# Early fusion block: text normalised before the memsets, coarse image levels mixed in another order, one root moved off GpSimd

## The chip, the cores and the metric

The kernel runs on one core of a Trainium2 chip. The metric is the device time of one execution in microseconds (us). The engines are TensorE (PE in the rows, its weight loads PEld), VectorE (DVE), ScalarE (ACT), GpSimd (POOL) and SyncE (SP, which only issues transfers). Each works through its own list of instructions in order; they wait for each other by semaphores.

## The reference

Two pictures of 64 x 64 pixels become 256 tokens each, by three levels of patches; 128 text tokens are put behind them; an attention layer and a sparse feed-forward layer follow. Only the head matters here:

```python
outs = [_level(x, idx, W, b, p, GP) for idx, W, b, p in Ws]      # 256, 64 and 16 tokens of 64 features
n_tokens = outs[0].shape[1]
outs = [outs[0]] + [_interp_linear(o, n_tokens) for o in outs[1:]]  # the two coarse levels, interpolated to 256
y = jnp.concatenate(outs, axis=-1)
h = y @ Wf.T + bf
...
h = jnp.concatenate([h, txt], axis=1)
h = h + attention(layernorm(h))          # 12 heads of 16, 384 tokens a picture
h = h + feed_forward(layernorm(h))
```

`_level` gathers patches in the order of `idx`, puts 16 together and multiplies by `W`. The interpolation is a fixed linear map, so it can stand ahead of `Wf` or behind it. A layernorm needs 1 / sqrt(variance + eps) for each token.

## The kernel before

768 tokens (2 batches x 384) stand in 6 tiles of 128, in the order 2, 5 (the text), 0, 3 (the first image part, `gt` = 0), 1, 4 (the second). For each pair of tiles the head does: normalise (`normalised` on VectorE), turn on TensorE (`turn_input`), copy (`copy_input` on ScalarE), multiply by the weights of Q, K and V (`project_tile`), split Q and K in high and low parts (`high_parts` on ScalarE, `low_parts` on VectorE), and turn these for the attention (`stacks` on TensorE: three groups of four transposes to a tile, banks 5, 6 and 7). Groups 0 and 2 are copied by ScalarE (`stacks`, line 933), group 1 by VectorE (`middle_stack`, line 1123). Each group signals `stack_psum`; a bank is written again when its copy is done.

Every engine's list is written by hand. TensorE's begins: `project_text`, `coarse_levels`, `image_base(0)`, `turn_image(0)`, `image_pixels(0)`, `project_images`, `attention(0)`. The attention begins when all six tiles' stacks are copied, so what delays the head delays everything behind it.

The patches come by 42 indirect transfers that GpSimd issues one after another: 8 for level 1, 2 for level 2, 32 for level 0 (16 for each image part, `got0[0]` and `got0[1]`). Between them stand two roots, `rstd = var_eps ** -0.5`: that of the text after the second transfer and that of the first image part after number 28 of the 32 (`ROOT_FIRST`), where GpSimd waits until VectorE has the variance (`mv_ready`).

`coarse_levels` on TensorE waits until the text's stacks are all copied (bank 6 is used again), folds the pixel weights (`w0f`, lines 480 and 878), turns the gathered patches `own1` and `own2` (lines 484, 488), multiplies by the level weights (492, 497) and interpolates each level to 512 columns (501, 503). ScalarE adds the bias (882, into the start of `gelu`). `image_base` adds these to bank 3 through `Wf` (510, 515); `image_pixels` (526) adds level 0, and `image_norm` on VectorE reads the bank.

VectorE's list begins: statistics of the text, six memsets around the text's normalisation, four casts of constants, then `project(0, 0, 2)` (with both text tiles' middle stacks), the two patch copies of lines 1206 and 1208, the copies for the coarse levels, and `image_norm(0)`. The semaphore that a GpSimd or VectorE instruction waits for is written in the line ahead of it.

Of the kernel before, what the change touches and what calls it, by code (L numbers as in the profile page):

```python
# [66 lines left out]
ROOT_FIRST = 28  # L67
# [126 lines left out]
def early_fusion(nc, rows0, rows1, rows2, index, txt, first, later, experts, halves, second, out):  # L194
# [4 lines left out]
    with ExitStack() as ctx:  # L199
# [61 lines left out]
        level1 = sb("level1", [P, EMBED])  # L261
        level2 = sb("level2", [32, EMBED])

        levels = gelu[0:EMBED, 0:2, :].rearrange("p c n -> p (c n)").rearrange("p (l n) -> p l n", l=3)
# [8 lines left out]
        half = sb("half", [P, NT])  # L273
        x_a = sb("x_a", [P, TOK])
# [64 lines left out]
        mv_ready = sem("mv_ready")  # L339
        rstd_ready = sem("rstd_ready")  # L340
# [89 lines left out]
        def _(pool):  # L430
            pool.wait_ge(in_idx, 16)
# [39 lines left out]
        def _(pe):  # L471
            mm = nc.tensor.matmul

            def coarse_levels():
# [3 lines left out]
                pe.wait_ge(in_tok, 16)  # L478
                for b in range(B):
                    last = mm(psum[0:96, 6, b * D:(b + 1) * D], w0_sb[:, b, :], wf_sb[0:EMBED, 0, :], start=True, stop=True)  # L480
                last.then_inc(folded, 1)
                pe.wait_ge(apart, 1)
                for b in range(B):
                    last = nc.tensor.transpose(psum[0:96, 0, b * P:(b + 1) * P], own1[:, b].rearrange("p j c -> p (j c)"), eye)
                last.then_inc(pe_tok, 1)
                pe.wait_ge(apart, 2)
# [4 lines left out]
                for jh in range(2):  # L491
                    last = mm(psum[:, 2, 0:EMBED], turned1[:, jh].rearrange("p b g -> p (b g)"), w1_sb[:, jh, :],
                              start=jh == 0, stop=jh == 1)
                last.then_inc(pe_tok, 1)
                pe.wait_ge(ev_tok, 2)
                for jh in range(8):
                    last = mm(psum[0:32, 3, 0:EMBED], turned2[:, jh].rearrange("p b g -> p (b g)"), w2_sb[:, jh, :],
                              start=jh == 0, stop=jh == 7)
                last.then_inc(pe_tok, 1)
                pe.wait_ge(ev_tok, 3)  # L500
                mm(psum[0:EMBED, 4, :], level1[:], interp1, start=True, stop=True).then_inc(pe_tok, 1)
                pe.wait_ge(ev_tok, 4)
                mm(psum[0:EMBED, 5, :], level2[:], interp2, start=True, stop=True).then_inc(pe_tok, 1)
                pe.wait_ge(ev_level, 2)

            def image_base(gt):
# [4 lines left out]
                for b in range(B):  # L511
                    n = 2 * b + gt
# [11 lines left out]
            def image_pixels(gt):  # L524
                pe.wait_ge(ev_level, 3 + gt)
# [30 lines left out]
            def turn_input(t):  # L556
# [3 lines left out]
                if t >= 4:  # L560
                    pe.wait_ge(ev_level, 4)
# [22 lines left out]
            def project_text():  # L584
# [3 lines left out]
                project_tile(0, 1)  # L588
                stacks(0, 0)
# [241 lines left out]
            pe.wait_ge(in_qkv, 16)  # L831
            project_text()
# [41 lines left out]
        def _(act):  # L874
            def coarse_levels():

                act.wait_ge(folded, 1)
                act.activation(w0f[:], psum[0:96, 6, 0:B * D].rearrange("p (b d) -> p b d", b=B), ACT.Copy)
                act.wait_ge(in_tok, 16)
                for lv in range(1, 3):  # L880
# [502 lines left out]
```

## Time and profile before

| | |
|---|---|
| time, median of 3 runs | 354.26 us (353.68 to 355.04) |
| time of the profiled execution | 353.87 us |
| its span, first to last instruction | 352.1 us (1.77 us lie around it) |
| mean granted TensorE clock | 0.821 of full speed |
| TensorE busy | 264.1 us, 75% |
| VectorE, ScalarE, GpSimd busy | 152.7, 127.6, 53.2 us |

Busy shares are means over the whole kernel. The change is in the first 80 us, so this stretch has to be read for itself: in order of time, with the wait ahead of each instruction in square brackets.

### The profile page before, as it was taken

How to read it: one execution, taken by the hardware profiler on the slowest of the kernel's cores; microseconds unless marked ns; L12 is line 12 of the kernel's file. 1: busy time of each engine (PE TensorE's matmuls, PEld its weight loads, DVE VectorE, ACT ScalarE, POOL GpSimd, SP SyncE). 2: the span in 40 equal slices, each digit the busy share in tenths (PEclk: the TensorE clock that was granted, in tenths of full speed). 3: DMA queues.
4: the chain of work that ended last, by engine and by line, in shares of the span. 5: the costliest groups of instructions: out<-in, count | busy, mean ns of one | idle time of the engine just before them, and what ended most of it. 6: DMA issues, size and time to landing. Idle time of an engine off the chain costs nothing.

```text
span 352.1 us, 3618 instructions
## 1 busy us (share of the span) xinstructions
PE 264.1 (75%) x1292; PEld 152.2 (43%) x1292; DVE 152.7 (43%) x340; ACT 127.6 (36%) x338; POOL 53.2 (15%) x65
## 2 busy tenths in 40 slices
PE   0572003969978999889749979979987879988995
PEld 0451002336745443334337463344865547433343
DVE  4520010021237987651254975263446363666123
ACT  1120001102323076668332325132550143666861
POOL 5777770021000000000010100000001121100000
PEclk9995555555689999999955688598999687999999
DMA  7100620000002000000000000000000000000001
GB/s 272 41 2 2 225 71 0 0 1 3 0 1 69 1 1 3 1 1 3 0 3 0 1 0 0 2 0 0 0 3 1 1 2 1 1 3 1 3 11 56
DMA packets 3601, 6.89 MB, mean 20 GB/s; under 512 B 1584, under 2 KB 2784, under 8 KB 3456
## 3 DMA queue, kind: packets, MB, share of 16 engines
q1 hardware_dynamic: 2240, 6.37, 5.0%
q0 software_dynamic: 1344, 0.30, 1.0%
q8 instruction: 10, 0.16, 0.2%
q14 instruction: 7, 0.06, 0.1%
HBM read 6.00 MB, written 0.59 MB: 19 GB/s over the span
## 4 chain that ended last, share of the span: by engine, by line
PE 59%; DVE 15%; ACT 9%; another core or an unknown queue 8%; issue 7%; POOL 1%; DMA 1%; SPq 0%; DVEq 0%
PE psum L764 7%; DVE neg_max L1168 7%; PE psum L754 6%; PE psum L634 5%; PE psum L732 5%; PE psum L628 4%; PE psum L551 4%; PE psum L702 3%; ACT prob L997 3%; PE psum L703 3%; PE psum L679 2%; PE psum L582 2%; PE psum L581 2%; PE psum L530 2%
## 5 line engine op out<-in xcount | busy, mean ns | idle before, releaser
L1168 DVE TENSOR_REDUCE neg_max<-psum 128x2 f32<-128x768 f32 x72 | 67.6, 956 | 37.2 <-PE psum L732 36.7
L997 ACT ACTIVATE prob<-psum 128x384 f32<-128x384 f32 x144 | 62.0, 493 | 23.5 <-PE psum L754 23.3
L754 PE MATMUL psum<-q_t,k_t 49*128 49x384 f32 x144 | 39.3, 436 | 4.8 <-ACT prob L997 4.7
L434 POOL DMA_INDIRECT gat<-rows,ix x42 | 40.2, 958 | 14.5 <-issue 12.3
L732 PE MATMUL psum<-k_t,q_t 48*128 48x384 f32 x144 | 33.0, 417 | 8.9 <-DVE neg_max L1168 5.6
L754 PEld LDWEIGHTS psum<-q_t,k_t 49*128 49x128 f32 x144 | 18.1, 186 | 33.8 <-ACT prob L997 24.7
L764 PE MATMUL psum<-prob,v_sb 128*32 128x384 f32 x288 | 30.3, 497 | 2.2 <-ACT out_t L1011 1.3
L441 POOL TENSOR_TENSOR rstd<-var_eps,half 128x3 f32<-128x3 f32 (+1 forms) x7 | 5.7, 814 | 142.0 <-DVE var_eps L1083 142.0
L732 PEld LDWEIGHTS psum<-k_t,q_t 48*128 48x128 f32 x144 | 15.6, 194 | 20.0 <-DVE neg_max L1168 11.0
L1123 DVE CAST q_t<-psum 128x256 fp32r<-128x256 f32 x12 | 5.0, 421 | 39.7 <-remote 25.9
L530 PE MATMUL psum<-first_sb,xn 128*128 128x128 f32 x12 | 4.7, 398 | 21.9 <-DVE xn L1097 16.8
L480 PE MATMUL psum<-later_sb 64*96 64x192 f32 x4 | 1.6, 544 | 25.0 <-ACT k_t L933 25.0
L634 PE MATMUL psum<-fc_sb,gelu 128*128 128x192 f32 x72 | 17.6, 410 | 2.0 <-DVE neg_max L1168 2.0
L933 ACT ACTIVATE k_t<-psum 128x512 fp32r<-128x512 f32 x12 | 7.4, 616 | 29.3 <-remote 26.9
L460 POOL TENSOR_TENSOR att<-att,xn 128x192 f32<-128x192 f32 x6 | 3.5, 591 | 91.7 <-ACT att L1015 91.7
L634 PEld LDWEIGHTS psum<-fc_sb,gelu 128*128 128x128 f32 x72 | 15.2, 238 | 4.1 <-DVE neg_max L1168 4.1
L948 ACT ACTIVATE nat_q<-psum 128x192 fp32r<-128x192 f32 x24 | 6.6, 328 | 25.0 <-PE psum L582 18.8
L628 PE MATMUL psum<-later_sb,first_sb 128*128 128x256 f32 x46 | 15.7, 455 | 0.0
L551 PE MATMUL psum<-first_sb,nat_q 128*128 128x128 f32 x72 | 12.2, 305 | 4.5 <-DVE k_t L1123 2.9
L702 PE MATMUL psum<-x_a,experts_sb 128*128 128x384 f32 x24 | 13.1, 636 | 3.0 <-ACT x_b L903 1.8
L1135 DVE TENSOR_TENSOR nat_q<-psum,nat_q 128x192 fp32r<-128x192 f32 x12 | 4.3, 356 | 24.1 <-ACT nat_k L948 18.0
L551 PE MATMUL psum<-first_sb,nat_k 128*128 128x128 f32 x72 | 11.3, 297 | 4.4 <-ACT k_t L933 4.4
(158 smaller groups left out, 395.9 us busy)
## 6 DMA issues: line engine op xcount, KB each, us to landing
later_sb<-later SPq DMA_DIRECT2D x1, 1642.0 KB
experts_sb<-experts SPq DMA_DIRECT2D x1, 966.0 KB
fc_sb<-halves SPq DMA_DIRECT2D x1, 768.0 KB
gelu<-halves SPq DMA_DIRECT2D x1, 768.0 KB
gat<-rows,ix POOLq DMA_INDIRECT x42
first_sb<-first SPq DMA_DIRECT2D x1, 640.0 KB, 4.0
first_sb<-second SPq DMA_DIRECT2D x1, 576.0 KB, 3.6
out<-att SPq DMA_DIRECT2D x6, 96.0 KB, 1.6
```

The source lines that it names most:

```text
L434: nc.gpsimd.indirect_dma_start(out=dst, out_offset=None, in_=rows, in_offset=bass.IndirectOffsetOnAxis(ap=index, axis=0)).then_inc(done, 16)
L530: nc.tensor.transpose(psum[:, bank, 0:P], src[:, t, 0:P], eye)
L551: last = nc.tensor.transpose(psum[:, 5 + u, i * P:(i + 1) * P], nat[:, t % 2, 2 * pair:2 * pair + 2, :], eye)
L628: mm(psum[:, bank, 0:256], eye, later_sb[:, 0:256], start=True, stop=True)
L634: last = mm(psum[:, bank, 0:D], gelu[:, c, t * P:(t + 1) * P], fc2_sb[:, c, :], start=c == 0, stop=c == MT - 1)
L702: mm(psum[:, 4 + n % 2, 0:SEQ], fc1_a[:, f * P:(f + 1) * P], x_a[:, tok], start=True, stop=False)
L703: mm(psum[:, 4 + n % 2, 0:SEQ], fc1_b[:, f * P:(f + 1) * P], x_b[:, tok], start=False, stop=True).then_inc(fc1_done, 1)
L732: mm(psum[:, bank_of[layer]["S", pair, qt] + a, 0:SEQ], q_t[rows, p, b * SEQ + qt * P:b * SEQ + (qt + 1) * P], k_t[rows, p, b * SEQ:(b + 1 ...
L754: mm(psum[:, 4 + n % SCORES, 0:SEQ], k_t[rows, p, b * SEQ + kt * P:b * SEQ + (kt + 1) * P], q_t[rows, p, b * SEQ:(b + 1) * SEQ], start=Tru ...
L764: last = mm(psum[VS * hl:VS * (hl + 1), 7, 0:SEQ], v_sb[:, TB * b + kt, h0 + hl, :], prob[:, (g * GROUP + hl) % PROBS, kt, :], start=kt == ...
L997: act.activation(prob[:, head % PROBS, i, :], psum[:, 4 + n % SCORES, 0:SEQ], ACT.Exp, scale=float(HD) ** -0.5).then_inc(exp_ready, 1)
L1168: dve.tensor_reduce(neg_max[:, g % 3, i, 2 * half_of:2 * half_of + 2], psum[:, bank:bank + 2, 0:SEQ], AX_X, ALU.max, negate=True).then_inc ...
```

## The change

Seven edits in the head; the rest is renumbering.

1. VectorE first clears `nat_q` and `nat_k`, then takes the text's statistics and normalises it; all of `v_sb` is cleared behind that. The rows of ones in `x_b` and `att_b` are written by GpSimd ahead of its transfers, and TensorE waits for them at its start.
2. The fold of the pixel weights is a function of its own, ahead of the text's stacks, in bank 4.
3. `coarse_levels` waits for the high and low parts only, no longer for the copies of the stacks.
4. The level products are made transposed (64 features on the partitions); their bias is added by ScalarE; both are then multiplied by `Wf`, and the interpolation is the product in `image_base`. The two 512-column products and their copies are gone.
5. The copy `turned2` is ScalarE's, no longer VectorE's.
6. Four casts of constants stand behind the coarse levels' last copy on VectorE.
7. The first image part's root: ScalarE takes a square root, VectorE a reciprocal and one Newton step of four instructions. GpSimd no longer stops at transfer 28.

```diff
 pool:
+    pool.memset(x_b[D2:D2 + 1, :], 1.0).then_inc(ones_ready, 1)
+    pool.wait_ge(ones_ready, 1)
+    pool.memset(att_b[D2:D2 + 1, :], 1.0).then_inc(ones_ready, 1)
+    pool.wait_ge(ones_ready, 2)
     pool.wait_ge(in_idx, 16)
...
-                if j == ROOT_FIRST:
-                    root(1, slice(0, NT, TB))
 pe, coarse_levels:
-                for done, n in ((high_ready, 4), (low_ready, 2), (stack_ready, 4), (stack_ready_v, 2)):
+                for done, n in ((high_ready, 4), (low_ready, 2)):
                     pe.wait_ge(done, n)
-                    last = mm(psum[:, 2, 0:EMBED], turned1[:, jh].rearrange("p b g -> p (b g)"), w1_sb[:, jh, :],
+                    mm(psum[0:EMBED, 2, 0:P], w1_sb[:, jh, :], turned1[:, jh].rearrange("p b g -> p (b g)"),
...
-                mm(psum[0:EMBED, 4, :], level1[:], interp1, start=True, stop=True).then_inc(pe_tok, 1)
-                pe.wait_ge(ev_tok, 4)
-                mm(psum[0:EMBED, 5, :], level2[:], interp2, start=True, stop=True).then_inc(pe_tok, 1)
-                pe.wait_ge(ev_level, 2)
+                pe.wait_ge(ev_level, 3)
+                mm(psum[:, 0, 0:D], level1_t[:], wf_sb[0:EMBED, 1, :], start=True, stop=True)
+                mm(psum[0:32, 1, 0:D], level2_t[:], wf_sb[0:EMBED, 2, :], start=True, stop=True).then_inc(pe_tok, 1)
+                pe.wait_ge(ev_tok, 2)
+                pe.wait_ge(ev_level, 4)
 pe, image_base:
-                    for lv in range(1, 3):
-                        mm(at, levels[:, lv - 1, n * P:(n + 1) * P], wf_sb[0:EMBED, lv, :], start=False, stop=False)
+                    mm(at, interp1[:, tok], level1[:], start=False, stop=False)
+                    mm(at, interp2[:, tok], level2[:], start=False, stop=False)
 pe, project_text:
                 project_tile(0, 1)
+                fold_pixels()
                 stacks(0, 0)
 act:
+            def spread_of_image():
+                act.wait_ge(mv_ready, 2)
+                act.activation(std[:], var_eps[:, 0:NT:TB], ACT.Sqrt).then_inc(std_ready, 1)
...
                 high_parts(0, 1)
+                copy_folded()
                 stacks(0, 0)
...
             turned_image(0)
+            spread_of_image()
             project_images()
 dve, image_norm:
+                if gt == 0:
+                    root_of_image()
...
+            def root_of_image():
+                y, v = rstd[:, 0:NT:TB], var_eps[:, 0:NT:TB]
+                dve.wait_ge(std_ready, 1)
+                link(dve.reciprocal(y, std[:]))
+                link(dve.tensor_tensor(square[:], y, y, ALU.mult))
+                link(dve.tensor_tensor(square[:], square[:], v, ALU.mult))
+                link(dve.tensor_scalar(square[:], square[:], -0.5, 1.5, ALU.mult, ALU.add))
+                link(dve.tensor_tensor(y, y, square[:], ALU.mult))
 dve, list:
+            dve.memset(nat_q[:], 0.0)
+            dve.memset(nat_k[:], 1.0).then_inc(consts_ready, 1)
             dve.wait_ge(in_txt, 16)
             moments(hid, 1e-5, range(2, NT, TB))
-            dve.memset(x_b[D2:D2 + 1, :], 1.0)
-            dve.memset(att_b[D2:D2 + 1, :], 1.0)
-            dve.memset(nat_q[:], 0.0)
-            dve.memset(nat_k[:], 1.0).then_inc(consts_ready, 1)
-            dve.memset(v_sb[:, 0:TB], 0.0)
             normalised(0, hid, xn, xn_ready, range(2, NT, TB))
-            dve.memset(v_sb[:, TB:NT], 0.0).then_inc(v_zeroed, 1)
+            dve.memset(v_sb[:], 0.0).then_inc(v_zeroed, 1)
...
-            dve.wait_ge(pe_tok, 2)
-            dve.tensor_copy(turned2[:], psum[0:96, 1, 0:B * P].rearrange(...)).then_inc(ev_tok, 1)
```

TensorE, before, from the last product of the second text tile (L582) to the first image part's pixels (L526); nat_q and nat_k are what the text's stacks turn, own the gathered patches:

```order
L582 MATMUL psum<-first_sb,x_b 128x384
L551 MATMUL psum<-first_sb,nat_q 128x128 x6
L551 MATMUL psum<-first_sb,nat_k 128x128 x6
L551 MATMUL psum<-first_sb,nat_q 128x128 x6
L551 MATMUL psum<-first_sb,nat_k 128x128 x6
L480 MATMUL psum<-later_sb 96x192 x2
L484 MATMUL psum<-first_sb,own 96x128 x2
L488 MATMUL psum<-first_sb,own 96x128 x2
L492 MATMUL psum<-later_sb,turned 128x64 x2
L497 MATMUL psum<-later_sb,turned 32x64 x8
L501 MATMUL psum<-later_sb,level 64x512
L503 MATMUL psum<-later_sb,level 64x512
```

The same place on TensorE after the change (L485 is the fold, L558 the stacks):

```order
L589 MATMUL psum<-first_sb,x_b 128x384
L485 MATMUL psum<-later_sb 96x192 x2
L558 MATMUL psum<-first_sb,nat_q 128x128 x6
L558 MATMUL psum<-first_sb,nat_k 128x128 x6
L558 MATMUL psum<-first_sb,nat_q 128x128 x6
L558 MATMUL psum<-first_sb,nat_k 128x128 x6
L494 MATMUL psum<-first_sb,own 96x128 x2
L496 MATMUL psum<-first_sb,own 96x128 x2
L500 MATMUL psum<-turned,later_sb 64x128 x2
L504 MATMUL psum<-turned,later_sb 64x32 x8
L508 MATMUL psum<-later_sb,level_t 128x192
L509 MATMUL psum<-later_sb,level_t 32x192
```

The fold moved ahead of the 24 text transposes, and two products with 192 columns stand where two with 512 stood.

GpSimd, before, its transfers and roots:

```order
L434 DMA gat<-rows,ix 128x24 x2
L441 ISA
L441 TENSOR_TENSOR rstd<-var_eps,half 128x2
L434 DMA gat<-rows,ix 128x24 x6
L434 DMA gat<-rows,ix 128x96 x2
L434 DMA gat<-rows,ix 128x6 x29
L441 TENSOR_TENSOR rstd<-var_eps,half 128x2
L434 DMA gat<-rows,ix 128x6 x3
```

And after:

```order
L435 MEMSET x_b 1x768
L437 MEMSET att_b 1x768
L442 DMA gat<-rows,ix 128x24 x2
L449 ISA
L449 TENSOR_TENSOR rstd<-var_eps,half 128x2
L442 DMA gat<-rows,ix 128x24 x6
L442 DMA gat<-rows,ix 128x96 x2
L442 DMA gat<-rows,ix 128x6 x32
```

The last three transfers follow the others at once, and two memsets stand ahead of the first.

ScalarE after the change, from the fold's copy to the first image part's copies (before, the stacks' copies were followed by w0f, two copies of 64x512 and turned):

```order
L886 ACTIVATE w0f<-psum 96x384
L951 ACTIVATE q_t<-psum 128x4x128
L951 ACTIVATE k_t<-psum 128x4x128
L951 ACTIVATE q_t<-psum 128x4x128
L951 ACTIVATE k_t<-psum 128x4x128
L891 ACTIVATE turned<-psum 96x256
L894 ACTIVATE level_t<-psum,later_sb 64x128
L895 ACTIVATE level_t<-psum,later_sb 64x32
L897 ACTIVATE level<-psum 32x192
L905 ACTIVATE turned<-psum 96x128
L901 ACT_TABLE_LOAD
L901 ACTIVATE std<-var_eps 128x2
```

A table load and a square root came in behind the image copy; another table load stands ahead of the first exponential of the attention.

## Rows read from the trace of the kernel before

**Rows 1.** Windows by stage: busy us of each engine (instructions), granted clock, DMA.
```profile
22.40:58.20 35.80, 3.60 (x20) 2.46 (x18) 2.47 (x8) 2.27 (x4) 22.71 (x25) 0.55 0.24 74
58.20:77.80 19.60, 15.86 (x45) 8.35 (x45) 3.18 (x12) 2.12 (x4) 1.04 (x2) 0.50 0.00 0
```

**Rows 2.** Timeline, VectorE and TensorE, start of the text.
```profile
4.14 0.62 DVE L1089 BATCH_NORM_STATS2 stats<-hid 128x6 f32<-128x192 f32 x2 [3.28 <-DMA hid<-txt]
...
5.08 0.17 DVE L1083 TENSOR_SCALAR var_eps<-mv 128x2 f32<-128x2 f32 x1
5.46 0.70 DVE L1188 MEMSET x_b<- 1x768 f32 x1 [0.21 <-issue]
...
7.33 1.34 DVE L1190 MEMSET nat_q<- 128x1536 f32 x1 [0.37 <-issue]
...
11.40 0.48 DVE L1097 TENSOR_SCALAR xn<-hid,mv,rstd 128x192 f32<-128x192 f32 x2
...
11.75 0.45 PE L530 MATMUL psum<-first_sb,xn 128*128 128x128 f32 x1 [11.75 <-DVE xn L1097]
```

**Rows 3.** Timeline, GpSimd: text root, last transfers, the image root.
```profile
5.33 0.73 POOL L441 TENSOR_TENSOR rstd<-var_eps,half 128x2 f32<-128x2 f32 x1 [0.27 <-DVE var_eps L1083]
...
51.48 0.95 POOL L434 DMA_INDIRECT gat<-rows,ix  x1 [0.31 <-issue]
76.56 0.73 POOL L441 TENSOR_TENSOR rstd<-var_eps,half 128x2 f32<-128x2 f32 x1 [24.13 <-DVE var_eps L1083]
```

**Rows 4.** Timeline, the text's last stack transposes (TensorE) and their copies (ScalarE, VectorE).
```profile
32.13 1.11 PE L551 MATMUL psum<-first_sb,nat_k 128*128 128x128 f32 x4 [4.35 <-ACT k_t L933]
...
22.25 0.63 ACT L933 ACTIVATE q_t<-psum 128x512 fp32r<-128x512 f32 x1
57.44 0.60 ACT L933 ACTIVATE k_t<-psum 128x512 fp32r<-128x512 f32 x1 [18.29 <-remote]
...
49.74 0.42 DVE L1123 CAST q_t<-psum 128x256 fp32r<-128x256 f32 x1 [23.13 <-remote]
50.58 0.26 DVE L1208 COPY own<-gat 128x192 f32<-128x192 f32 x1
```

**Rows 5.** Timeline, TensorE, ScalarE, VectorE: the coarse levels and the first image part.
```profile
58.24 1.56 PE L480 MATMUL psum<-later_sb 64*96 64x192 f32 x4 [25.00 <-ACT k_t L933]
59.74 0.66 PE L484 MATMUL psum<-first_sb,own 128*96 128x128 f32 x2
60.91 1.11 PE L492 MATMUL psum<-later_sb,turned 96*128 96x64 f32 x4
61.95 1.92 PE L497 MATMUL psum<-later_sb,turned 96*32 96x64 f32 x16
68.43 1.65 PE L510 MATMUL psum<-later_sb 65*128 65x384 f32 x2 [0.77 <-ACT gelu L882]
70.01 2.92 PE L515 MATMUL psum<-later_sb,gelu 64*128 64x192 f32 x8
72.86 0.45 PE L521 MATMUL psum<-first_sb,gat 128*96 128x128 f32 x1
...
73.35 0.27 ACT L887 ACTIVATE turned<-psum 96x128 f32<-96x128 f32 x1 [4.97 <-PE psum L521]
...
75.36 0.63 DVE L1071 BATCH_NORM_STATS2 stats<-psum 128x6 f32<-128x192 f32 x2 [11.24 <-PE psum L526]
76.38 0.55 DVE L1074 COPY hid<-psum 128x384 f32<-128x384 f32 x1
77.40 0.67 DVE L1097 TENSOR_SCALAR xn<-hid,mv,rstd 128x192 f32<-128x192 f32 x2 [0.47 <-POOL rstd L441]
```

**Rows 6.** Timeline, ScalarE's table load, the second image part's turn, the attention's first exponential.
```profile
0.72 1.28 ACT L894 ACT_TABLE_LOAD   x1 [0.72 <-PEq L1377]
...
94.14 0.27 PE L521 MATMUL psum<-first_sb,gat 128*96 128x128 f32 x1
...
123.44 0.87 ACT L997 ACTIVATE prob<-psum 128x384 f32<-128x384 f32 x2 [3.48 <-PE psum L754]
```

More of the change, by code:

```diff
@@ L66 @@
 LN3_STEP = STEPS + 1
-ROOT_FIRST = 28
 MLP = 4 * D
@@ L260, in early_fusion @@
         turned2 = sb("turned2", [96, 8, B, 16])
-        level1 = sb("level1", [P, EMBED])
-        level2 = sb("level2", [32, EMBED])
-        levels = gelu[0:EMBED, 0:2, :].rearrange("p c n -> p (c n)").rearrange("p (l n) -> p l n", l=3)
+        level1_t = sb("level1_t", [EMBED, P])
+        level2_t = sb("level2_t", [EMBED, 32])
+        level1 = sb("level1", [P, D])
+        level2 = sb("level2", [32, D])
         fc2_b = gelu[:, 4:MT, :].rearrange("p c n -> p (c n)").rearrange("p (c d) -> p c d", c=KC)
@@ L273, in early_fusion @@
         half = sb("half", [P, NT])
+        std = sb("std", [P, B])
+        square = sb("square", [P, B])
         x_a = sb("x_a", [P, TOK])
@@ L339, in early_fusion @@
         mv_ready = sem("mv_ready")
+        ones_ready = sem("ones_ready")
+        std_ready = sem("std_ready")
         rstd_ready = sem("rstd_ready")
@@ L472, in _, with fold_pixels @@
             mm = nc.tensor.matmul
+            def fold_pixels():
+                pe.wait_ge(in_tok, 16)
+                pe.wait_ge(turned, 2)
+                for b in range(B):
+                    last = mm(psum[0:96, 4, b * D:(b + 1) * D], w0_sb[:, b, :], wf_sb[0:EMBED, 0, :], start=True, stop=True)
+                last.then_inc(folded, 1)
             def coarse_levels():
-                for done, n in ((high_ready, 4), (low_ready, 2), (stack_ready, 4), (stack_ready_v, 2)):
+                for done, n in ((high_ready, 4), (low_ready, 2)):
                     pe.wait_ge(done, n)
-                pe.wait_ge(in_tok, 16)
+                pe.wait_ge(apart, 2)
                 for b in range(B):
[L480 to L486, printed above, removed]
+                    nc.tensor.transpose(psum[0:96, 0, b * P:(b + 1) * P], own1[:, b].rearrange("p j c -> p (j c)"), eye)
                 for b in range(B):
@@ L874, in _, with copy_folded @@
         def _(act):
+            def copy_folded():
+                act.wait_ge(folded, 1)
+                act.activation(w0f[:], psum[0:96, 4, 0:B * D].rearrange("p (b d) -> p b d", b=B), ACT.Copy)
             def coarse_levels():
[L877 to L880, printed above, removed]
-                    act.wait_ge(pe_tok, 4 + lv)
-                    act.activation(levels[:, lv - 1, :], psum[0:EMBED, 3 + lv, :], ACT.Identity,
-                                   bias=tok_bias_sb[:, lv:lv + 1]).then_inc(ev_level, 1)
+                act.wait_ge(pe_tok, 1)
+                act.activation(turned2[:], psum[0:96, 1, 0:B * P].rearrange("p (b j g) -> p j b g", b=B, j=8),
+                               ACT.Copy).then_inc(ev_level, 1)
+                act.wait_ge(pe_tok, 2)
+                act.activation(level1_t[:], psum[0:EMBED, 2, 0:P], ACT.Identity, bias=tok_bias_sb[:, 1:2]).then_inc(ev_level, 1)
+                act.activation(level2_t[:], psum[0:EMBED, 4, 0:32], ACT.Identity, bias=tok_bias_sb[:, 2:3]).then_inc(ev_level, 1)
+                act.wait_ge(pe_tok, 3)
+                act.activation(level2[:], psum[0:32, 1, 0:D], ACT.Copy).then_inc(ev_level, 1)
+            def spread_of_image():
+                act.wait_ge(mv_ready, 2)
+                act.activation(std[:], var_eps[:, 0:NT:TB], ACT.Sqrt).then_inc(std_ready, 1)
             def turned_image(gt):
@@ L1075, in image_norm @@
                 dve.wait_ge(image_copied, gt + 1)
-                normalised(1 + gt, hid, xn, xn_ready, tiles)
+                if gt == 0:
+                    root_of_image()
+                normalised(gt, hid, xn, xn_ready, tiles)
+            def root_of_image():
[6 more added lines that the diff above has]
+                link(dve.tensor_tensor(y, y, square[:], ALU.mult))
             def settle(eps, tiles):
@@ L1106, in second_norm @@
                 tiles = range(b * TB, (b + 1) * TB)
-                normalised(3 + 2 * b, hid, xn, xn_ready, tiles)
+                normalised(2 + 2 * b, hid, xn, xn_ready, tiles)
                 dve.wait_ge(xn_ready, NT + (b + 1) * TB)
@@ L1298, in _ @@
             choose(0)
-            normalised(6, xn, y0, y_ready, range(TB, NT))
+            normalised(5, xn, y0, y_ready, range(TB, NT))
             expert_input(0, 0)
```

32 lines of the change are left out of this document (13 added, 19 removed).

## Prediction, made before the changed kernel was run

> **What bounds the kernel now.** I read the page's table of slices first: over the whole kernel TensorE is busy three quarters of the span, but early on there are some slices in which it hardly works. So I cut the head into windows. From 22.4 to 58.2 us, 35.8 us, TensorE is busy 3.60 us, VectorE 2.47, ScalarE 2.27; only GpSimd works, 22.7 us of transfers [rows 1]. From 58.2 to 77.8 TensorE is busy 15.86 of 19.6 us at a granted clock of 0.50, which is 1.2 GHz [rows 1]: that stage is the coarse levels and the first image part, one chain of products and copies.
>
> What does the head wait for in the empty window? In the timeline, TensorE starts the last group of the second text tile's transposes at 32.13 us, right behind the copy that frees the bank. But the copies that wait for the transposes come late: the first tile's first copy starts at 22.25, the second tile's middle copy at 49.74, its last copy at 57.44, 25 us after its transposes were started, and what released it is "remote", that is, the trace names no instruction [rows 4]. Six groups of transposes are released between 22.25 and 57.44, 7.0 us apart in the mean. The fold waits for the last of these copies and starts at 58.24 [rows 5]. VectorE's copies of the patches stand behind the middle copy and run at 50.58 [rows 4].
>
> I don't know what this delay is. What the rows show is that it lies in the stretch in which GpSimd issues its transfers one after another, 1.26 us apart (0.95 and 0.31 ahead of it), the last before the image root at 51.48 [rows 3], and that it is gone 6 us after that one. TensorE ran the text's first turn at 11.75 [rows 2] beside such transfers without it. What the change is worth hangs on what this delay does.
>
> **The change part by part.** *The text's start.* The variance is there at 5.25 and GpSimd's root ends at 6.06 [rows 2, 3], but VectorE is then in its memsets and normalises at 11.40; TensorE starts 0.35 later [rows 2]. With the memsets of `nat_q` and `nat_k` ahead of the text's arrival (1.34 us each, over before the text arrives at 4.14 [rows 2]) it normalises at about 6.1 and TensorE starts at 6.46: 5.3 us sooner. The ones on GpSimd have no row there; the nearest is VectorE's 0.70 for the same 1x768 [rows 2], and 0.73 is GpSimd's root over two columns [rows 3]. I take 0.7 each, done before the index list has arrived; nothing waits longer then. At four times that, transfers and the text's root would be some 3 us later. The rest of `v_sb`'s memset is covered, since VectorE waits for the first product anyway.
>
> *The fold,* 1.56 us [rows 5], goes ahead of the text's stacks, where it delays them by as much. So the stacks start 5.3 - 1.56 = 3.7 us sooner than now.
>
> *The coarse levels,* counted from the release of the text's last copy (57.44 now). Now 17.92 us pass to the statistics at 75.36 [rows 5]. After: two pairs of turns, 0.66 and about 0.43 more, 1.1; the two copies side by side, at the 0.42 of a 256-column one [rows 4], with hand-offs 0.5; level 1, 1.11, and level 2, 1.92 [rows 5] (weights and moving operand change places; I keep the rows' times); two ScalarE copies, 0.27 for one of 128 columns [rows 5], together 0.5; two products of 192 columns, four passes at 2.92/8 [rows 5], 1.5; a copy of 192 columns, between 0.27 and 0.42, 0.4 with hand-off; then from the base's first product to the statistics as now, 75.36 - 68.43 = 6.93 [rows 5]. Sum 13.96, a gain of 3.96 us. Out of the path are the fold and the two 512-column products with their copies. If the own turns were already run when the last copy is released, 1.1 more.
>
> *The root.* Now the normalisation starts at 77.40 behind GpSimd's 0.73 [rows 3, 5]. After, ScalarE's square root (0.27 as the copy above) lies beside VectorE's copy of `hid`, which ends at 76.93 [rows 5]. Then five chained instructions of two columns; the nearest is 0.17 for one such [rows 2], with a hand-off of 0.04, 1.05 together: normalised at 78.03, a loss of 0.63 us. Should each cost no more than half of that the loss is nothing; at 0.3 each it is 1.1.
>
> *GpSimd's three last transfers* now go at 52.7 to 55.3 and no longer behind the root. Nothing waits for them: the second part's turn is at 94.14 [rows 6]. But if the delay lasts as long as transfers go, it lasts 3 x 1.26 = 3.8 us longer.
>
> *The casts* moved on VectorE lie beside TensorE's image base. *Two table loads* are new on ScalarE, 1.28 each by the one at the start [rows 6]. The order puts the first behind the image copy, which ends at 73.62 [rows 5]; it would end at 74.9, ahead of the variance at 76.5. The second stands ahead of the first exponential, before which ScalarE idles 3.48 us [rows 6]. I count both as nothing; uncovered they cost 2.56. The Trainium skill (ScalarE: Activation LUTs, Table sets: the hidden batching unit) counts a switch between exp and sqrt as two loads and advises against mixing them; by that rule the sum would be 2.56 worse; that a load comes when the set changes agrees with this kernel's one row of it, whether it is covered no row shows.
>
> *When is the last copy released?* This is the open term. If the delay goes with the text's own work, the release moves with its start: 3.7 us sooner. If it ends with the transfers, 3.8 us later. The rows don't say which; TensorE also has more to do in the stretch. I take the middle, 57.44 as now.
>
> **The sum.** -3.96 + 0.63 = -3.3 us against the profiled execution's own 353.87 us (span 352.1 and 1.77 around it): 350.6. That execution lies 0.39 below the median of 354.26, within the spread of its three runs, so I carry nothing over. By the bounds of the release it is 346.9 to 354.4, the likeliest case's own range.
>
> **The rivals.** *The delay goes away.* Were the text's stacks copied as promptly as the later tiles' are, the first part would wait for its own transfers only, and the second part's turn could follow the last transfer (issued by 56.2) instead of standing at 94.14: some 37 us less, 317. For it: with a start 3.7 us sooner some of the stacks are over before 22.25, up to where the copies are prompt now [rows 4]. Against: the coarse turns and products then fall into the stretch themselves. If only part of it goes, or if this stage is granted the full clock, 334 to 345.
>
> *Nothing to speak of.* The release moves to 61.2 with the transfers: 354.4. With the table loads on the path and the release as now: 353.2.
>
> *Slower: each signal of TensorE in that stretch costs 7 us.* The fold's signal now stands there, and ScalarE's copy of it is ahead of the text's copies in its list; behind that, the turned patches' signal. Two more at 7.0 are 14 us, against 5.3 for the sooner start and 3.3 for the shorter chain: 353.87 + 5.4 = 359.3. For it speaks that the wait was 7.0 us a group, with four transposes in each; against it, that it ended soon after the transfers. It decides from a release later than 57.44 + 3.3 + 1.8 = 62.5.
>
> **How the numbers follow.** A measurement of this kernel can tell about 0.5% from no change, 1.8 us: faster is below 352.5, slower above 356.0. The likeliest case has 0.50, 0.37 of it below 352.5. The delay gone, or a good part of it, 0.17. Nothing, 0.17, of which 0.04 is above 356. The slower one 0.16. Together faster 0.54, same 0.26, slower 0.20. For eight in ten I go from 334, which leaves out the delay gone altogether, to 357, which leaves out half of the slower case.
>
> **What would show it.** TensorE's first turn at 6.5 and not 11.75; the last text copy (k_t) between 53.7 and 61.2, released by "remote" as now; from it to the statistics about 14.0 instead of 17.9 us; the five small instructions in 1.05 us, with the table load ended before the variance; the last transfer issued at 55.3. I am wrong if the last text copy starts before 30 us or after 62.5, if the coarse products themselves wait for "remote", or if ScalarE's square root starts later than 0.1 us behind the variance.

## The result, and the profile after

The change makes the kernel 1.8% faster: 350.70 us (median of 10) against 356.32 (median of 10 of the kernel before, beside it), ratio 0.982, 95% interval 0.977 to 0.987. A second measurement, e5 below, gave 0.984 (0.978 to 0.990). The forecast was 350.6. Executions of one kernel spread by up to 15 us with the clock that TensorE was granted (the changed one took 342.60 us at a mean of 0.855 and 357.81 at 0.808), so the ratios compare the executions near the fastest of each kernel, and a profile is that of one execution alone.

The head of the timeline after the change, GpSimd, VectorE and TensorE:

```profile
0.73 0.73 POOL L435 MEMSET x_b<- 1x768 f32 x1 [0.29 <-POOLq L1399]
...
1.52 0.73 POOL L437 MEMSET att_b<- 1x768 f32 x1
...
5.89 0.72 POOL L449 TENSOR_TENSOR rstd<-var_eps,half 128x2 f32<-128x2 f32 x1
6.66 0.67 DVE L1129 TENSOR_SCALAR xn<-hid,mv,rstd 128x192 f32<-128x192 f32 x2 [1.49 <-POOL rstd L449]
...
7.18 0.45 PE L537 MATMUL psum<-first_sb,xn 128*128 128x128 f32 x1 [7.18 <-DVE xn L1129]
...
16.73 1.59 PE L485 MATMUL psum<-later_sb 64*96 64x192 f32 x4
```

TensorE starts 4.6 us sooner than in [rows 2]. From the last text copy to the first image part, the same profile shows:

```profile
48.71 0.64 PE L496 MATMUL psum<-first_sb,own 128*96 128x128 f32 x2
...
55.66 0.94 POOL L442 DMA_INDIRECT gat<-rows,ix  x1 [0.30 <-issue]
58.25 0.60 ACT L951 ACTIVATE k_t<-psum 128x512 fp32r<-128x512 f32 x1 [21.11 <-remote]
63.15 0.38 ACT L891 ACTIVATE turned<-psum 96x256 f32<-96x256 f32 x1 [4.30 <-remote]
63.15 0.42 DVE L1232 COPY turned<-psum 96x256 f32<-96x256 f32 x1 [15.01 <-remote]
...
69.30 1.62 PE L517 MATMUL psum<-later_sb 65*128 65x384 f32 x2 [0.50 <-DVE level L1234]
...
74.29 0.45 PE L528 MATMUL psum<-first_sb,gat 128*96 128x128 f32 x1
...
75.06 1.28 ACT L901 ACT_TABLE_LOAD   x1
...
76.86 0.63 DVE L1091 BATCH_NORM_STATS2 stats<-psum 128x6 f32<-128x192 f32 x2 [6.97 <-PE psum L533]
...
77.81 0.17 DVE L1115 TENSOR_SCALAR var_eps<-mv 128x2 f32<-128x2 f32 x1
...
78.01 0.20 ACT L901 ACTIVATE std<-var_eps 128x2 f32<-128x2 f32 x1 [1.66 <-DVE var_eps L1115]
78.47 0.17 DVE L1104 RECIPROCAL rstd<-std 128x2 f32<-128x2 f32 x1
...
79.46 0.67 DVE L1129 TENSOR_SCALAR xn<-hid,mv,rstd 128x192 f32<-128x192 f32 x2
```

The 4.6 us have gone: the last text copy waits for "remote" as in [rows 4], until 58.25, and then the turned patches wait for "remote" too, until 63.15, though the last of their transposes was started at 48.71. The first image part is normalised at 79.46, 2.06 us later than in [rows 5]. Yet the second part and the attention come sooner (the last two rows are ScalarE's second table load and its first exponential):

```profile
93.46 0.63 DVE L1091 BATCH_NORM_STATS2 stats<-psum 128x6 f32<-128x192 f32 x2 [0.33 <-PE psum L533]
...
106.81 8.50 DVE L1200 TENSOR_REDUCE neg_max<-psum 128x2 f32<-128x768 f32 x9
...
115.39 1.28 ACT L1016 ACT_TABLE_LOAD   x1
118.86 0.87 ACT L1016 ACTIVATE prob<-psum 128x384 f32<-128x384 f32 x2 [2.19 <-PE psum L762]
```

In the kernel before, in its first profile, the second part's statistics and the attention's first reduction stand at 96.41 and 111.42. The difference of the two spans, 352.1 - 345.9 = 6.2 us, is made up of +1.50 up to the first part's statistics (75.36 to 76.86), -4.45 from there to the second part's (21.05 to 16.60) and -3.25 behind (255.69 to 252.44). So the gain lies in stages that the change doesn't touch, but for the root of the first part, which costs 0.56 there. That asks for experiments on two things: the delay called "remote", and which edit pays.

### The profile page after: what moved, and what is told of

Read it like the earlier page. It is cut to its first block, busy times and chain, and to the rows that moved or that the text cites. A ratio compares the mean times of both kernels' runs of the same rounds, so it can differ in the third digit from the quotient of the medians.

```text
span 345.9 us, 3625 instructions
## 1 busy us (share of the span) xinstructions
PE 256.0 (74%) x1292; PEld 148.3 (43%) x1292; DVE 151.4 (44%) x340; ACT 130.2 (38%) x343; POOL 53.8 (16%) x66
## 4 chain that ended last, share of the span: by engine, by line
PE 61%; DVE 14%; another core or an unknown queue 8%; ACT 8%; issue 6%; POOL 2%; DMA 0%; POOLq 0%; DVEq 0%
PE psum L772 7%; DVE neg_max L1200 7%; PE psum L762 6%; PE psum L642 5%; PE psum L558 5%; PE psum L740 5%; PE psum L636 4%; PE psum L710 3%; ACT prob L1016 3%; PE psum L711 3%; PE psum L588 2%; PE psum L589 2%; PE psum L687 2%; PE psum L537 2%
## 5 line engine op out<-in xcount | busy, mean ns | idle before, releaser
L449 POOL TENSOR_TENSOR rstd<-var_eps,half 128x3 f32<-128x3 f32 (+1 forms) x6 | 5.0, 834 | 136.7 <-DVE var_eps L1115 136.6
L1155 DVE CAST q_t<-psum 128x256 fp32r<-128x256 f32 x12 | 5.0, 420 | 38.9 <-issue 23.1
L642 PE MATMUL psum<-fc_sb,gelu 128*128 128x192 f32 x72 | 18.3, 421 | 1.6 <-DVE neg_max L1200 1.5
L642 PEld LDWEIGHTS psum<-fc_sb,gelu 128*128 128x128 f32 x72 | 16.2, 251 | 4.0 <-DVE neg_max L1200 4.0
L558 PE MATMUL psum<-first_sb,nat_q 128*128 128x128 f32 x72 | 12.1, 303 | 3.6 <-DVE k_t L1155 2.1
L558 PE MATMUL psum<-first_sb,nat_k 128*128 128x128 f32 x72 | 11.4, 298 | 4.4 <-issue 4.4
L943 ACT ACTIVATE gelu<-psum 128x384 f32<-128x384 f32 x12 | 5.9, 490 | 19.9 <-PE psum L711 19.9
```

What stands on the lines that cost most here:

```text
L558: last = nc.tensor.transpose(psum[:, 5 + u, i * P:(i + 1) * P], nat[:, t % 2, 2 * pair:2 * pair + 2, :], eye)
L642: last = mm(psum[:, bank, 0:D], gelu[:, c, t * P:(t + 1) * P], fc2_sb[:, c, :], start=c == 0, stop=c == MT - 1)
```

## The experiments

Theory 1: the delay belongs to the stretch of GpSimd's indirect transfers and ends with them. Its rival, theory 2: it belongs to the text's own work and moves with its start. A third came up on the way. The table gives, for each profile, the start of the text's normalisation, of its last copy (`k_t`, second tile), of the first copy of turned patches, of the two image parts' statistics, all from the timelines, and the ratio to the kernel before.

| kernel | text xn | last k_t | turned | stats 1 | stats 2 | span | ratio (95%) |
|---|---|---|---|---|---|---|---|
| before | 11.40 | 57.44 | 60.44 | 75.36 | 96.41 | 352.1 | |
| before again, e12 | 11.20 | 57.96 | 60.96 | 73.55 | 95.25 | 351.8 | |
| changed | 6.66 | 58.25 | 63.15 | 76.86 | 93.46 | 345.9 | 0.982 (0.977 to 0.987) |
| changed again, e4 | 6.88 | 47.85 | 59.05 | 73.83 | 91.11 | 348.0 | |
| changed again, e5 | 6.80 | 40.94 | 52.12 | 73.87 | 91.27 | 345.0 | 0.984 (0.978 to 0.990) |
| e6, edit 1 alone | 6.59 | 42.77 | 57.47 | 72.77 | 89.21 | 353.6 | 0.983 (0.977 to 0.989) |
| e7, edits 2 to 7 | 11.42 | 62.43 | 63.33 | 77.06 | 94.55 | 355.3 | 1.002 (0.996 to 1.008) |
| e8, edits 1 to 6 | 6.58 | 56.04 | 58.85 | 72.57 | 88.37 | 344.5 | 0.986 (0.981 to 0.991) |
| e3, 8 transposes more | 6.66 | 59.47 | 62.97 | 76.69 | 93.13 | 342.5 | 1.012 (0.997 to 1.027) |
| e9, fewer signals | 6.74 | 46.67 | 57.38 | 73.54 | 97.14 | 358.0 | 0.985 (0.966 to 1.004) |
| e10, more signals | 6.60 | 41.83 | 52.33 | 73.37 | 90.15 | 346.8 | 0.983 (0.968 to 0.997) |
| e1, no indirect transfer | 6.10 | 22.02 | 23.47 | 35.23 | 52.52 | 309.5 | 0.882 (0.870 to 0.894) |
| e2, 26 of 42 | 6.60 | 37.74 | 40.58 | 54.30 | 71.14 | 324.3 | 0.928 (0.913 to 0.943) |
| e11, 16 held back | 6.64 | 37.77 | 40.59 | 54.31 | 73.30 | 331.8 | 0.959 (0.948 to 0.970) |

**The transfers (e1, e2).** In e1 all 42 indirect transfers are replaced by four plain ones from SyncE, in e2 the last 16 by one. Both leave out the gathering by index for these patches, so that they compute with patches in another order.

```diff
 e2 (the wait for these transfers, on TensorE, is left out here):
-            for j in range(32):
+            for j in range(16):
                 gather(gat0[:, j, :], rows0, ix0[:, j:j + 1], got0[j // GP])
 sp:
+            sp.dma_start(gat0[:, 16:32, :], rows0[2048:4096, :].rearrange("(p j) c -> p j c", j=16)).then_inc(got0[1], 16)
```

> The changed kernel with all 42 indirect transfers replaced by four plain ones that SyncE issues (the patches then come in their natural order, so the output is another one). Theory 1, the late signals of TensorE go with GpSimd's indirect transfers: the text's last copy starts before 25 us, the first image part's statistics before 45 (76.9 now), and the time falls by 30 to 45 us, to about 305 to 320. Theory 2, the late signals come from TensorE's own work (transposes, the clock) and the transfers only happen to lie beside them: the last copy stays near 58 us and the time within 3 us of the changed kernel's.

> The changed kernel with the last 16 of the 42 indirect transfers (the second image part's) replaced by one plain transfer, in natural order, so the output is another one. Theory 1: GpSimd's transfers end at about 36 us instead of 56.6, the text's last copy starts between 36 and 45 us, and the time falls by 13 to 21 us, to about 330 to 338. Theory 2: last copy near 58, time unchanged within 3 us.

Timeline of e1, ScalarE's last text copy and the turned patches, then VectorE's statistics:

```profile
22.02 0.60 ACT L950 ACTIVATE k_t<-psum 128x512 fp32r<-128x512 f32 x1 [0.28 <-PE psum L557]
23.47 0.38 ACT L890 ACTIVATE turned<-psum 96x256 f32<-96x256 f32 x1 [0.85 <-PE psum L495]
...
35.23 0.63 DVE L1090 BATCH_NORM_STATS2 stats<-psum 128x6 f32<-128x192 f32 x2 [6.97 <-PE psum L532]
```

And of e2, GpSimd's last transfer and ScalarE's copies:

```profile
35.70 0.94 POOL L443 DMA_INDIRECT gat<-rows,ix  x1 [0.30 <-issue]
...
37.74 0.60 ACT L952 ACTIVATE k_t<-psum 128x512 fp32r<-128x512 f32 x1 [12.01 <-remote]
40.58 0.38 ACT L892 ACTIVATE turned<-psum 96x256 f32<-96x256 f32 x1 [2.24 <-remote]
```

Without indirect transfers "remote" is gone: each copy names its product and comes at once, and the kernel takes 308.98 us. With 26 of them, the turned patches, the last copy that waits for "remote" ahead of the statistics, come 4.9 us behind the start of the last transfer; the kernel takes 326.20 us, less than the 330 to 338 expected. The delay comes with these transfers and ends with them; on that theory 1 stands. What in them makes it, GpSimd's issuing or their packets, these two runs don't tell apart. The bulk loads of weights aren't it: in e5 the DMA engines are busy with them at 40 to 45 us (share 0.98) and hardly at 25 to 35 and 50 to 55 (0.06 to 0.09), while copies wait for "remote" from 24 to 63 us. From the turned patches to the statistics it is 13.7 us in e2 as in the first profile of the change; in e1, part of it at full clock, 11.8.

**More work, fewer signals, more signals (e3, e9, e10).** Is it a price per TensorE instruction or per signal? Three edits of the changed kernel:

```diff
 e3:
...
                 fold_pixels()
+                for n in range(8):
+                    nc.tensor.transpose(psum[:, 3, 0:P], eye, eye)
 e9, text tiles alone, stacks:
-                    last.then_inc(stack_psum, 1)
+                    if u == 2: last.then_inc(stack_psum, 3)
 e10, text tiles alone, stacks, second transpose of four:
+                    last.then_inc(spare, 1)
```

> The changed kernel with 8 more transposes on TensorE between the fold and the text's stacks, into a bank that nothing reads. If the signals drain at a rate by instruction of TensorE (24 transposes took 39 us in the changed kernel, 1.6 us each), the text's copies are released 13 us later each and the time grows by 5 to 13 us. If they only wait for a time or for the end of the transfers, the last copy stays between 57 and 60 us and the time grows by no more than 2 us.

> The changed kernel with one signal of TensorE for a text tile's stacks in place of three (two in the stretch, not six); the transposes are the same. Theory 3 (in the stretch TensorE's signals come out one behind another, 2.8 to 11.3 us apart, so each that is raised there costs): the text's last copy before 30 us (41 to 58 in the changed kernel), the turned patches at 33 to 42 (52 to 63), though the two signals of the level products then fall into the stretch too; statistics of the first part at 69 to 72 (74 to 77), 0.985 to 0.995 of the changed kernel, 0.968 to 0.978 of before. Theory 1 (everything that is late comes when the transfers end): turned patches 52 to 63 and the statistics 74 to 77 as now, 0.98 to 0.985 of before.

> The changed kernel with six more signals of TensorE in the text's stacks, to a semaphore that nobody waits for; no more transposes. Theory 3: six more signals at 2.8 to 11.3 us each fill the stretch up to its end, so the turned patches come at 63 to 72, after the last transfer (52 to 63 in the changed kernel), the statistics at 76 to 85; 1.01 to 1.03 of the changed kernel. Theory 1, by which eight more transposes had cost nothing: turned patches 52 to 63, statistics 74 to 77, 0.98 to 0.985 of before.

Timeline of e3, ScalarE's text copies:

```profile
22.35 0.60 ACT L953 ACTIVATE q_t<-psum 128x512 fp32r<-128x512 f32 x1 [6.13 <-remote]
30.78 0.60 ACT L953 ACTIVATE k_t<-psum 128x512 fp32r<-128x512 f32 x1 [7.83 <-remote]
37.77 0.60 ACT L953 ACTIVATE q_t<-psum 128x512 fp32r<-128x512 f32 x1 [6.39 <-issue]
59.47 0.60 ACT L953 ACTIVATE k_t<-psum 128x512 fp32r<-128x512 f32 x1 [21.10 <-remote]
```

The same of e5, which is the changed kernel itself; the last two rows are the turned patches and the copy of a level:

```profile
16.97 0.60 ACT L951 ACTIVATE q_t<-psum 128x512 fp32r<-128x512 f32 x1 [1.11 <-PE psum L558]
24.05 0.60 ACT L951 ACTIVATE k_t<-psum 128x512 fp32r<-128x512 f32 x1 [6.48 <-remote]
26.89 0.60 ACT L951 ACTIVATE q_t<-psum 128x512 fp32r<-128x512 f32 x1 [2.24 <-PE psum L558]
40.94 0.60 ACT L951 ACTIVATE k_t<-psum 128x512 fp32r<-128x512 f32 x1 [13.45 <-remote]
52.12 0.38 ACT L891 ACTIVATE turned<-psum 96x256 f32<-96x256 f32 x1 [10.59 <-remote]
63.43 0.36 ACT L894 ACTIVATE level_t<-psum,later_sb 64x128 f32<-64x128 f32 x1 [10.93 <-remote]
```

Of e9, with one signal a tile:

```profile
46.18 0.60 ACT L955 ACTIVATE q_t<-psum 128x512 fp32r<-128x512 f32 x1 [22.01 <-issue]
46.67 0.59 ACT L955 ACTIVATE k_t<-psum 128x512 fp32r<-128x512 f32 x1
57.38 0.38 ACT L895 ACTIVATE turned<-psum 96x256 f32<-96x256 f32 x1 [10.11 <-remote]
```

Theory 3, a price per signal, falls: with two signals for the text's stacks in place of six the second tile is copied at 46.18, no sooner than its last group in e5 (40.94), and its statistics are at 73.54; with six more signals they are at 73.37. The Trainium skill (TensorE: Matmul & The Clock Gate, "The cost: per-tile semaphore tail") gives 26.3 ns for each increment where every small packed product signals; that six more cost nothing to be seen agrees, while waits of 10 to 20 us are not of that kind.

A price per transpose is not settled. Beside e5, the first copy of e3 is 5.4 us later (22.35 for 16.97) and its last 18.5; beside the changed kernel's first profile it is 3.0 (19.40 there) and 1.2, and its first statistics, at 76.69, lie within those of the change's three profiles (73.83 to 76.86). So these places don't show that more work of TensorE makes the copies later. Its time is 1.012 of before, which can't be told from no change, but its interval (0.997 to 1.027) lies above the changed kernel's (0.977 to 0.987); its profile is of its fastest execution (344.30 us, the median of four is 353.47). That eight more transposes cost nothing, as the expectation of e10 has it, is therefore not shown either.

**Which edit pays (e4 to e8).** e4 and e5 are the changed kernel again.

> The changed kernel once more, for a second profile. In the first, TensorE's granted clock rose at 84.8 us, in the profile of before at 94.1. If the gain came from that sooner rise, and its place varies from run to run, this profile's rise is elsewhere and its time moves with it by about half of the difference. The chain up to the first image part's normalisation, 79.5 us, stays within 1 us.

> The changed kernel again, beside the kernel before on the chip of these runs, where one look gave 349.83 us against a median of 350.64. If the 1.8% of the first comparison is the change's own: 0.978 to 0.987 of before. If it came with the chip or with the moment: 0.99 to 1.0.

The gain is the change's own: e5 came out at 0.984. In e4 the clock rose at 83.2 us and the first image part was normalised at 76.43, 3.0 us sooner than in the first profile and not within 1 us of it; yet its time is 349.83 us for 347.68. So neither place decides the time by itself.

e6 is the kernel before with edit 1, e7 the changed kernel without edit 1, e8 the changed kernel without edit 7 (the rest of these edits, as listed in the section on the change, is left out here):

```diff
 e6 = before with this, e7 = changed with this taken back:
+            dve.memset(nat_q[:], 0.0)
+            dve.memset(nat_k[:], 1.0).then_inc(consts_ready, 1)
             dve.wait_ge(in_txt, 16)
...
 e8 = changed with this, and without ScalarE's and VectorE's root:
                 gather(gat0[:, j, :], rows0, ix0[:, j:j + 1], got0[j // GP])
+                if j == 28:
+                    root(1, slice(0, NT, TB))
```

> Edit 1 alone on the kernel before: the text normalised ahead of the memsets, ones on GpSimd. Theory 1 (what is late ends with the indirect transfers, which start 0.7 us later and are as many): TensorE's first turn at 7.2 us, but the release of the text's last copy and the first part's statistics within 1.5 us of before, ratio 0.998 to 1.004. Theory 2 (the delay goes with the text's own work): all of it about 4.5 us sooner, ratio 0.987.

> Edits 2 to 7 without edit 1: the text is normalised behind the memsets as before, all else is as in the changed kernel. Theory 1: first turn at 11.7 us and yet turned patches and statistics within 1.5 us of the changed kernel (59 to 63 and 73 to 77), the same time as the changed kernel within 0.5%. Theory 2: these stages 4 to 5 us later than in the changed kernel, 1.3% slower than it.

> Edits 1 to 6 without edit 7: the first image part's root is GpSimd's again, behind transfer 29 of 32, so the first 29 run through and three wait for the variance. Theory 1: the stretch ends 3.8 us sooner, turned patches at 55 to 59, statistics 3 to 4 us sooner than in the changed kernel; three transfers at 75 to 80 us may then hold up signals for some us there; 0.990 to 1.0 of the changed kernel. Theory 2: as the changed kernel up to the statistics, and 0.4 us more or less behind them for the root's place.

By the ratios edit 1 alone gives the whole gain, 0.983, and the other six alone give none, 1.002. The ratio of e6 rests on two executions; the median of all its six is 351.21 us, for 352.42 of the kernel before, at a mean clock of 0.820 for 0.825. An estimate that allows for the clock (least squares over the executions of e5 to e8 and of the kernel before beside them, 3.3 us of span for each 0.01 of mean granted clock) puts e5 2.7 us, e6 4.7 and e8 4.3 below the kernel before and e7 1.9 above it, each give or take 0.8. So edit 1 pays, and edits 2 to 7 seem to cost some 2 us rather than bring something. How much of the gain comes by the clock, this doesn't separate: for e9 and e10, which are the changed kernel but for the signals, the same estimate leaves 0.3 and 0.4, give or take 0.9.

Here theory 1's numbers failed and theory 2's size was met, but not in the place that it names. Timeline of e6, the text's last copy, the fold's copy and the first turned patches:

```profile
42.77 0.60 ACT L939 ACTIVATE k_t<-psum 128x512 fp32r<-128x512 f32 x1 [15.53 <-remote]
...
53.97 0.49 ACT L884 ACTIVATE w0f<-psum 96x384 f32<-96x384 f32 x1 [10.60 <-remote]
57.47 0.42 DVE L1212 COPY turned<-psum 96x256 f32<-96x256 f32 x1 [23.20 <-remote]
```

The last copy is early, but the fold's copy and the turned patches wait for "remote", so that the first part's statistics are 0.8 to 2.6 us sooner than in the two profiles of before. The second part's are 6.0 to 7.2 sooner. In e7 the places are those of theory 1 (turned patches at 63.33, statistics at 77.06), while the time, 1.8% behind e5, is that of theory 2.

e8, where GpSimd stops at transfer 29 again, has its turned patches at 58.85 and its statistics 1.3 to 4.3 us sooner than the changed kernel's three profiles, as theory 1 says, though these three differ by 3.0 among themselves; in the ratio nothing of it is seen (0.986).

**The kernel before again (e12).**

> The kernel before, a second look. In its first profile the first image part's statistics start at 75.36 us, the granted clock goes to full at 94.1 and the second part's statistics start at 96.41, 21.05 us behind the first's; in the kernels with edit 1 it is 15.8 to 17.4 us with the clock up by 79.5 to 84.8. If the slow clock in the first image part belongs to the kernel before: rise at 90 to 97, second part's statistics 95 to 97. If it was chance in that one execution: rise at 82 to 87, second part's statistics at 92 to 93, and then only the 1.5 to 2.8 us up to the first part's statistics can be edit 1's.

Timeline of e12, VectorE:

```profile
60.96 0.42 DVE L1210 COPY turned<-psum 96x256 f32<-96x256 f32 x1 [5.43 <-PE psum L484]
...
73.55 0.63 DVE L1071 BATCH_NORM_STATS2 stats<-psum 128x6 f32<-128x192 f32 x2 [8.91 <-PE psum L526]
...
95.25 0.63 DVE L1071 BATCH_NORM_STATS2 stats<-psum 128x6 f32<-128x192 f32 x2 [0.33 <-PE psum L526]
```

Windows of e12 (columns as in [rows 1]; the granted clock is the third number from the end):

```profile
62.00:66.00 4.00, 4.00 (x21) 2.33 (x20) 0.44 (x2) 0.00 (x0) 0.00 (x0) 0.50 0.00 0
66.00:70.00 4.00, 3.23 (x11) 1.58 (x11) 0.00 (x0) 1.36 (x2) 0.00 (x0) 0.93 0.00 0
70.00:93.00 23.00, 19.51 (x53) 13.22 (x52) 4.79 (x16) 4.14 (x15) 3.65 (x4) 0.50 0.01 1
94.00:97.00 3.00, 1.22 (x8) 0.60 (x6) 2.26 (x8) 0.86 (x2) 0.55 (x1) 1.00 0.00 0
```

The same stage in e5, the changed kernel:

```profile
62.00:83.00 21.00, 14.35 (x31) 7.81 (x32) 4.41 (x19) 3.73 (x12) 0.00 (x0) 0.50 0.01 1
84.00:93.00 9.00, 7.24 (x41) 4.93 (x39) 4.31 (x15) 3.44 (x9) 0.52 (x1) 1.00 0.00 0
```

In the second look the first part's statistics are at 73.55, level with e4's and e5's. But here the clock was up for a while: 0.93 in the mean from 66 to 70 us, where the first look has 0.50, and from the turned patches to the statistics it took 12.59 us for 14.92. So up to there the change is worth between 1.5 us sooner (e4, e5) and 1.5 later (its first profile) at the slow clock, and a gain of that size can't be told. From there to the second part's it is again long, 21.70 us, with the clock at 0.50, which is 1.2 GHz, from 70 to 93; in e5 the clock is at 1.00, 2.4 GHz, from 84 on, and the stage takes 17.40. The stage is 15.8 to 17.5 us in e3, e4, e5, e6, e7, e8, e10 and the first profile of the change; in e9 it is 23.6, in an execution with the clock at 0.50 there up to 96 us (the slowest of that kernel, 359.76 us). So the clock was late in both profiles of the kernel before, and it can still be late with the edits. (The first profile of the change prints 1.00 from well ahead of 84.8 us, but `image_base` starts with a product of 1.62 us there and in e5 alike, so it too ran at the slow clock.) What decides it isn't shown: ahead of the stage, from 57 to 77 us, TensorE is busy 14.21 us in e12 and 8.96 in e5, but 14.50 in e6, where the stage is short. e7, without edit 1, has a short stage too (17.49), with the clock up at 86.8; its second statistics, at 94.55, are still 0.7 to 1.9 us sooner than in the kernel before, and its span is 3.2 to 3.5 longer. So an early clock in this stage isn't enough for a shorter kernel.

**A version that beats both (e11).** The second image part isn't needed until some 90 us, and its 16 transfers are what keeps the stretch going. So GpSimd waits ahead of them for TensorE's third coarse signal:

```diff
             for j in range(32):
+                if j == GP:
+                    pool.wait_ge(pe_tok, 3)
                 gather(gat0[:, j, :], rows0, ix0[:, j:j + 1], got0[j // GP])
```

> The changed kernel with the 16 transfers of the second image part held back on GpSimd until the coarse levels are multiplied (a wait on TensorE's third coarse signal). Up to there it should go as with 26 transfers: turned patches at 40.6 and statistics at 54 to 58. Then 16 transfers run for 20 us, some 45 to 65. Theory 1 and theory 3: TensorE's signals of the first image part are late there in turn (the text's were 2.8 to 11.3 us apart), 12 stack groups among them, and part of the 20 us is given back: 0.95 to 0.98 of before. If only the first transfers of a program delay signals: 0.93 of before, as without these 16 transfers.

Timeline of e11, GpSimd's first held transfer, then VectorE:

```profile
46.52 0.96 POOL L442 DMA_INDIRECT gat<-rows,ix  x1 [9.83 <-PE psum L511]
...
40.59 0.42 DVE L1234 COPY turned<-psum 96x256 f32<-96x256 f32 x1 [9.39 <-remote]
54.31 0.63 DVE L1093 BATCH_NORM_STATS2 stats<-psum 128x6 f32<-128x192 f32 x2 [6.96 <-PE psum L535]
...
69.02 0.36 DVE L1166 COPY v_sb<-psum 128x192 f32<-128x192 f32 x1 [3.91 <-remote]
...
73.30 0.63 DVE L1093 BATCH_NORM_STATS2 stats<-psum 128x6 f32<-128x192 f32 x2 [0.33 <-PE psum L535]
```

335.07 us, 3.1 to 5.3% faster than the kernel before, with the full computation. The first part's statistics come 19.6 us sooner than in e5, level with e2. Of that 2.2 us are given back at once: a copy of V waits for "remote" until 69.02, and the second statistics are at 73.30 for e2's 71.14. The rest of the distance to e2 (7.5 us of span) lies behind the head. That is within the expectation, 0.95 to 0.98.

## Why the prediction was right

The number was right, and half of the working behind it wasn't.

- **The text's start**: 6.1 and 6.46 were forecast, 6.66 and 7.18 came, 4.6 us sooner and not 5.3. GpSimd's memsets took 0.73 each and were over at 2.25. Yet its first transfer starts at 3.33 for 2.64 before, and so the root at 5.89 for 5.33 in [rows 3]. That goes with edit 1 (3.27 in e6, 2.85 in e7), but the row of the transfer waits 1.09 us for the index list behind the memsets, so how it comes about isn't shown.
- **The release of the last text copy** was kept at 57.44, with bounds from 53.7 to 61.2. It was 58.25, 47.85 and 40.94 in three executions: in two of them it was sooner than both bounds, and the time doesn't follow it (347.68, 349.83 and 346.81 us).
- **The coarse levels, -3.96 us: this step failed.** It counted from the text's last copy, as if what TensorE does behind it came promptly. The turned patches' own signal is late as well, by 4.9 us in the first profile and 11.2 in e4 and e5, and in e5 that of the level products is 11.3 behind it. From the last text copy to the statistics it is 18.6, 26.0 and 32.9 us in the three profiles, not 13.96. The prediction's own sign of being wrong, coarse products that wait for "remote", has come in substance: the copies of the turned patches wait for it, and in e5 those of the level products too. From the turned patches on it is 13.71; my terms from there make 12.86, and most of the difference is in `image_base`, 4.99 us (69.30 to 74.29) for the 4.43 kept from [rows 5].
- **The root, +0.63**: from statistics to normalisation 2.60 us for 2.04, so +0.56. The five small instructions took 0.99 for 1.05. The table load ends at 76.34, ahead of the variance, and the square root starts 0.03 behind it. The second load runs at 115.39, 1.28 us long, and the first exponential starts at 118.86, behind a product of TensorE: both covered, as counted. The Trainium skill's two loads for exp and sqrt (ScalarE: Activation LUTs, Table sets: the hidden batching unit) are there in the trace of the change, which the one load of before, at the start, couldn't show; going against its advice not to mix them cost nothing here, where waits cover both.
- **The last transfer** was issued at 55.66, as forecast (55.3). e8, which holds three transfers back as before, has its first statistics 1.3 to 4.3 us sooner than the three profiles of the change.
- **What made the time**: -3.3 was the sum; the two profiles differ by 6.2, and the terms of the sum account for none of that gain (+1.50 and +0.56 fall to them). 4.45 is the stage of the first image part, where TensorE got its full clock some 10 us sooner. The prediction had that only as a clause of a rival, "if this stage is granted the full clock", at 334 to 345, with 0.17 for all of that rival.
- **The rivals**: the delay does not go away with an earlier start. Without the transfers, and so without it, the kernel takes 309 us; 317 was estimated with the transfers still there, so e1 doesn't test that figure. The slower one, 7 us for each signal of TensorE, is refuted by e9 and e10.

So the sum was right by chance: up to the first part's statistics, where it has its -3.96, the three profiles of the change lie between 1.5 us sooner and 1.5 later than the first of before, and the time was made in stages that no term spoke of. That edit 1 pays is measured (e6, e7); that the stage of the first image part is short where the clock rises in it is what the windows show; why an earlier text start should bring the clock sooner is open, and so is how much of the gain comes by it (e7). No run held the clock fixed. Behind the second statistics the profiles with all 42 transfers spread from 249 us (e3) to 264 (e6), so the 3.2 us by which the change's first profile is shorter there than the first of before are within that spread.

## What to carry to other kernels

Where a wait names no releaser, find out what else runs in that stretch before a chain is costed across it: here the first image part moved with the end of GpSimd's transfers (e1, e2, e11), and one added wait on GpSimd (0.959 with the seven edits) gave more than the seven edits alone (0.984). A chain should be counted from the event that holds it up, not from the copy that happens to be late in one profile. Profile the kernel before twice where the granted clock changes near the edit: its two looks differ by 1.8 us at the first statistics, over half of the gain that was forecast. And where executions spread with the clock by more than the gain, look at several of each kernel beside one another before an edit is given the credit.

## What the hardware showed

While GpSimd issues small indirect transfers one behind another (1.25 us apart), other engines see what TensorE has finished late and in order: 8 to 20 us late in e5 and e9 (the own turns of e5 end at 33.4 and are copied from 52.1 on), where the same copies come within 1 us in e1. In e5 the gaps grow wider later in the stretch: the releases of two groups of four transposes are 2.84 us apart (24.05 and 26.89), those behind the last group 11.2 and 11.3, whether two pairs of transposes or ten products lie between. Between releases behind one another the gaps here come near multiples of 0.70 us (2.8, 7.0, 11.2); 11.2 stands between two releases in nine of the eleven profiles with all 42 transfers from the start on, and in e9, with one signal for twelve transposes, the gap is 23.1 (23.08 to 46.18). TensorE itself starts promptly when it is released (own turns at 32.36 in e5, 0.15 behind the copy of the patches). Why signals come so isn't shown.
